# A four-layer graph network kernel: the norm's later steps in the last graph pass, and the value product in the attention passes, moved one unit later

## The diff under test

In the last graph pass VectorE does `inner_norm` of unit n-2 in unit n, and no longer that of n-1. The second `rstd` on GpSimd, `normed` on ScalarE, the load of the residual rows and the store follow one unit later than before. The third tile of the next group's transposed rows is made in the first unit of a group and no longer in the second, on TensorE, ScalarE and GpSimd, and GpSimd takes the low parts of the tiles one by one. The first graph pass runs the same function, so that the rows and the store change place there as well; its `inner_norm` stays.

In the attention passes the value product and the output product are those of unit n-2, the value product right behind the scores of unit n; the transposed probabilities stay at n-1. The copy of the value product, its low part (or the division in layer 1), the residual, the norm, the row load and the store move one unit later with them. No arithmetic is added or left out.

```diff
@@ attention_pass, sync: the rows and the store
+            def rows(n, i, s):
+                if inside(n, units):
+                    if counted(n - 1):
+                        sp.wait_ge(dve_res if wo else pool_res, n - 1)
+                    sp.dma_start(xr[s % 2][:, :], src_u[i, s]).then_inc(s_xr[s % 2], 16)
...
+                    rows(n - 1, *((i, s - 1) if s else (i - 1, UNITS - 1)))
+                    store(n - 3, *((i, s - 3) if s == 3 else (i - 1, s + 1)))
...
@@ -335,7 +338,7 @@
             def group(i, pair, par):
                 for s in range(UNITS):
                     n, b = i * UNITS + s, s % 2
-                    rstd(n - 2, b)
+                    rstd(n - 3, 1 - b)
                     pool.wait_ge(dve_mx, n + 1)
                     if counted(2 * (n - 1)):
                         pool.wait_ge(pe_t, 2 * (n - 1))
@@ -344,19 +347,21 @@
                                             ALU.subtract).then_inc(pool_sub, 1)
                     value_bias(n, par, s)
                     if not wo:
-                        add_rows(n - 1, pair * 4 + 2 * par + (s - 1) // 2, (s - 1) % 2)
+                        add_rows(n - 2, pair * 4 + 2 * par + s // 2 - 1, b)
                         continue
-                    output_bias(n - 1, pair * 4 + 2 * par + (s - 1) // 2, (s - 1) % 2)
+                    output_bias(n - 2, pair * 4 + 2 * par + s // 2 - 1, b)
                     pool.wait_ge(dve_rinv, n + 1)
                     nc.gpsimd.tensor_tensor(pr[b][:, :, :], pr[b][:, :, :],
                                             st[b][:, 5, :].unsqueeze(2).to_broadcast([P, HEADS, NODES]),
                                             ALU.mult).then_inc(pool_p, 1)
 
             over_groups(pool, groups, group)
-            output_bias(units - 1, units // 2 - 1, 1)
-            if not wo:
-                add_rows(units - 1, units // 2 - 1, 1)
-            rstd(units - 2, 0)
+            for n in (units - 2, units - 1):
+                if wo:
+                    output_bias(n, n // 2, n % 2)
+                else:
+                    add_rows(n, n // 2, n % 2)
+                rstd(n - 1, 1 - n % 2)
             rstd(units - 1, 1)
 
         @block.tensor
@@ -502,25 +507,24 @@
             def group(i, pair, par):
                 for s in range(UNITS):
                     n = i * UNITS + s
-                    ppar, ps = (par, s - 1) if s else (1 - par, UNITS - 1)
+                    ppar, ps = (par, s - 2) if s >= 2 else (1 - par, s + 2)
                     scores(n, par, s)
+                    values(n - 2, ppar, ps)
                     fill(i, par, s, 0)
-                    probs_T(n - 1, ps % 2)
+                    probs_T(n - 1, 1 - s % 2)
                     fill(i, par, s, 1)
-                    values(n - 1, ppar, ps)
-                    if wo:
-                        fill(i, par, s, 2)
                     if s < UNITS - 1:
                         scores_may(n + 1, i, s + 1)
                     else:
                         scores_may(n + 1, i + 1, 0)
-                    if not wo:
-                        fill(i, par, s, 2)
-                    output(n - 1, ps % 2)
+                    output(n - 2, ps % 2)
+                    fill(i, par, s, 2)
 
             scores_may(0, 0, 0)
             over_groups(pe, groups, group)
+            values(units - 2, 1, UNITS - 2)
             probs_T(units - 1, 1)
+            output(units - 2, 0)
             values(units - 1, 1, UNITS - 1)
             output(units - 1, 1)
 
@@ -620,24 +624,20 @@
             def group(i, pair, par):
                 for s in range(UNITS):
                     n = i * UNITS + s
+                    values(n - 2, s % 2)
                     fill(i, par, s, 0)
                     probs_T(n - 1, (s - 1) % 2)
 
                     if s < 2:
                         fill(i, par, s, 1)
-                        values(n - 1, (s - 1) % 2)
                         exp(n, s % 2)
-                    elif s == 2:
+                    else:
                         exp(n, s % 2)
                         fill(i, par, s, 1)
-                        values(n - 1, (s - 1) % 2)
-                    else:
-                        exp(n, s % 2)
-                        values(n - 1, (s - 1) % 2)
-                        fill(i, par, s, 1)
                     fill(i, par, s, 2)
 
             over_groups(act, groups, group)
+            values(units - 2, 0)
             probs_T(units - 1, 1)
             values(units - 1, 1)
 
@@ -776,19 +776,21 @@
                 ni[0] = i
                 for s in range(UNITS):
                     n = i * UNITS + s
-                    count = pair * 4 + 2 * par + s // 2 - 1
-                    residual(n - 2, count, s % 2)
+                    count = pair * 4 + 2 * par + (s - 3) // 2
+                    residual(n - 3, count, 1 - s % 2)
                     softmax_max(n, par, s)
-                    normed(n - 2, count, s % 2)
+                    low_part(n - 2, s % 2)
+                    normed(n - 3, count, 1 - s % 2)
                     if s == 2:
                         edges(i + 1, pair + (1 if par else 0), 1 - par)
-                    low_part(n - 1, (s - 1) % 2)
                     softmax_sum(n, s)
                     fill(i, par, s)
 
             over_groups(dve, groups, group)
-            low_part(units - 1, 1)
-            for n in (units - 2, units - 1):
+            low_part(units - 2, 0)
+            for n in (units - 3, units - 2, units - 1):
+                if n == units - 2:
+                    low_part(n + 1, 1)
                 residual(n, n // 2, n % 2)
                 normed(n, n // 2, n % 2)
 
...
@@ -1008,18 +1014,21 @@
                 for s in range(UNITS):
                     n = i * UNITS + s
                     if ends:
-                        rstd(n - 2, s % 2, epst, 17, dve_mv2, pool_ve2, pool_rs2)
+                        rstd(n - 3, 1 - s % 2, epst, 17, dve_mv2, pool_ve2, pool_rs2)
                     left_right(n, s % 2, LEFT)
+                    if s == 0:
+                        rows_low(i + 1, 1 - par, (0,))
                     rstd(n - 1, (s - 1) % 2, epsi, 6, dve_mv, pool_ve, pool_rs)
                     left_right(n, s % 2, RIGHT)
                     if s < 2:
-                        rows_low(i + 1, 1 - par, ((0, 1), (2,))[s])
+                        rows_low(i + 1, 1 - par, (s + 1,))
                     for step in ((), (), (1, 2), (3,))[s]:
                         attention(i + 1, 1 - par, step)
 
             over_groups(pool, groups, group)
             rstd(units - 1, 1, epsi, 6, dve_mv, pool_ve, pool_rs)
             if ends:
+                rstd(units - 3, 1, epst, 17, dve_mv2, pool_ve2, pool_rs2)
                 rstd(units - 2, 0, epst, 17, dve_mv2, pool_ve2, pool_rs2)
                 rstd(units - 1, 1, epst, 17, dve_mv2, pool_ve2, pool_rs2)
 
@@ -1122,8 +1131,8 @@
                     else:
                         ppar, ps, ga[0] = 1 - par, UNITS - 1, 2 * i
                     project(n, i, par, s, LEFT)
-                    if s < 2:
-                        rows_T(i + 1, 1 - par, (2 * s,))
+                    if s == 0:
+                        rows_T(i + 1, 1 - par, (0,))
                     context(n - 1, ppar, ps)
                     project(n, i, par, s, RIGHT)
                     if s == 3:
@@ -1133,6 +1142,8 @@
                     if s == 1:
                         products(i + 1, 1 - par)
                     project(n, i, par, s, SELF)
+                    if s == 0:
+                        rows_T(i + 1, 1 - par, (2,))
 
             over_groups(pe, groups, group)
             ga[0] = 2 * groups
@@ -1209,11 +1220,11 @@
                 for s in range(UNITS):
                     n, b = i * UNITS + s, s % 2
                     left_right(n, b, LEFT)
-                    if s < 2:
-                        rows_T(i + 1, 1 - par, (2 * s,))
+                    if s == 0:
+                        rows_T(i + 1, 1 - par, (0,))
                     if s == 2:
                         attention(i + 1, 1 - par, 1)
-                    normed(n - 2, pair * 4 + 2 * par + s // 2 - 1, b)
+                    normed(n - 3, pair * 4 + 2 * par + (s - 3) // 2, 1 - b)
                     left_right(n, b, RIGHT)
                     if s == 0:
                         rows_T(i + 1, 1 - par, (1,))
@@ -1231,7 +1244,8 @@
             standardise(units - 1, 1)
             for n in (units - 2, units - 1):
                 relu(n, units // 2 - 1, n % 2)
-                normed(n, units // 2 - 1, n % 2)
+            for n in (units - 3, units - 2, units - 1):
+                normed(n, n // 2, n % 2)
 
         @block.vector
         def _(dve):
@@ -1360,7 +1374,10 @@
                     if s == 3:
                         attention(i + 1, 1 - par, 3)
                         attention(i + 1, 1 - par, 4)
-                    inner_norm(n - 1, pair * 4 + 2 * par + (s + 1) // 2 - 1, 1 - b)
```

(17 more changed lines are left out.)

## The computation

```python
def attention(x, bias, Wq, Wk, Wv, bv, Wo, bo):            # layers 0 and 3
    q, k, v = heads(x @ Wq.T), heads(x @ Wk.T), heads(x @ Wv.T + bv)
    p = softmax(einsum('bqhd,bkhd->bhqk', q, k) * scale + bias[:, None])
    return einsum('bhqk,bkhd->bqhd', p, v).reshape(b, n, h) @ Wo.T + bo

def layer(h, params):                                       # layer 2, twice
    u = einsum('bid,bjd->bij', h, h) / temper
    delta = softmax(u) * adjacency_matrix
    attn = delta / (sum(delta, axis=-1, keepdims=True) + 1e-10)
    hl, hs, hr = h @ wl.T + b_l, h @ ws.T + b_s, h @ wr.T + b_r
    ctx = (einsum('bij,bjd->bid', attn * upper, hl) + diagonal(attn)[..., None] * hs
           + einsum('bij,bjd->bid', attn * lower, hr))
    o = (ctx - mean(ctx)) / sqrt(var(ctx) + LN_EPS) * g + beta
    return relu(o)

x = layernorm(x + L0(x, adj, adj)); x = layernorm(x + L1(x, adj))
x = layernorm(x + L2(x, adj));      x = layernorm(x + L3(x, adj))
```

## The kernel as it stood

| | before |
|---|---|
| median of 3 runs | 2920.33 us (2918.25 to 2920.56) |
| profiled execution | 2920.63 us, its span 2918.9 us |
| TensorE busy | 2676.6 us (92%) |
| VectorE busy | 2204.6 us (76%) |
| GpSimd busy | 1906.2 us (65%) |
| ScalarE busy | 1441.8 us (49%) |

### Profiler output for the unedited kernel

How to read it: one execution, slowest core, us unless ns; L and a number is a source line. 1 busy time by engine, 2 the same in 40 slices (tenths; PEclk the granted TensorE clock), 3 DMA queues, 4 the chain that set the end, 5 groups by cost and what they waited for, 6 DMA issues and landing times. The chain is left out here.

```text
span 2918.9 us, 67000 instructions
## 1 busy us (share of the span) xinstructions
PE 2676.6 (92%) x22942; PEld 2351.3 (81%) x22942; DVE 2204.6 (76%) x3795; ACT 1441.8 (49%) x2968; POOL 1906.2 (65%) x2229
## 2 busy tenths in 40 slices
PE   7999999977999999599999888888887899999996
PEld 6888888866778778599999877777776688888885
DVE  4888888874777777577777667777777488888886
ACT  4555555535566666344444344444444455555553
POOL 2766766762666666577777567767776267766766
PEclk9999999988999999699999989999999999999998
DMA  3222222113222222312212132222221122222211
GB/s 108 70 67 68 66 66 68 55 42 96 78 76 81 81 76 63 99 53 68 64 55 67 56 102 71 69 68 71 69 68 48 57 70 67 68 66 68 66 58 39
DMA packets 179134, 200.54 MB, mean 69 GB/s; under 512 B 56516, under 2 KB 179016, under 8 KB 179016
## 3 DMA queue, kind: packets, MB, share of 16 engines
q1 hardware_dynamic: 179016, 198.99, 22.2%
HBM read 136.03 MB, written 62.91 MB: 68 GB/s over the span
## 5 line engine op out<-in xcount | busy, mean ns | idle before, releaser
L413 PE MATMUL l_ps_p<-l_xT,l_w 128*128 128x512 f32 x2592 | 677.5, 406 | 6.5 <-DVE l_xT L655 4.5
L1088 PE MATMUL l_ps_h<-l_w,l_hT 128*128 128x384 f32 x3456 | 678.9, 342 | 0.0
L1088 PEld LDWEIGHTS l_ps_h<-l_w,l_hT 128*128 128x128 f32 x3456 | 612.6, 191 | 2.6
L413 PEld LDWEIGHTS l_ps_p<-l_xT,l_w 128*128 128x128 f32 x2592 | 467.8, 189 | 110.7 <-issue 8.3
L342 POOL TENSOR_TENSOR l_pr<-l_sc,l_st 128x768 f32<-128x768 f32 x192 | 289.4, 1507 | 368.7 <-DVE l_st L693 341.1
L1178 ACT ACTIVATE l_hp<-l_hf 128x384 fp32r<-128x384 f32 x256 | 134.7, 526 | 474.5 <-DVE l_hf L1300 470.4
L312 POOL TENSOR_TENSOR v<-v,l_bvs 128x768 f32<-128x768 f32 x192 | 368.6, 1920 | 0.0
L999 POOL TENSOR_TENSOR l_hp<-l_hf,l_hp 128x384 fp32r<-128x384 f32 x256 | 272.0, 1062 | 134.4 <-ACT l_hp L1178 131.7
L407 PE MATMUL l_ps_p<-l_w,l_xT 128*128 128x384 f32 x1728 | 349.5, 347 | 7.6 <-ACT l_k L561 3.7
L574 ACT ACTIVATE v<-l_ps_p 64x192 f32<-64x192 f32 x768 | 250.5, 326 | 188.0 <-PE l_ps_p L407 179.1
L407 PEld LDWEIGHTS l_ps_p<-l_w,l_xT 128*128 128x128 f32 x1728 | 291.6, 188 | 27.3 <-issue 8.8
(11 more groups left out here) (129 smaller groups left out, 4761.1 us busy)
## 6 DMA issues: line engine op xcount, KB each, us to landing
rows<-l_yo SPq DMA_DIRECT2D x256, 192.0 KB, 1.9
l_xa<-rows SPq DMA_DIRECT2D x64, 768.0 KB, 5.0
l_xr<-rows SPq DMA_DIRECT2D x192, 192.0 KB, 2.4
l_xa<-in_x SPq DMA_DIRECT2D x16, 768.0 KB, 4.8
l_xr<-in_x SPq DMA_DIRECT2D x64, 192.0 KB, 2.4
out<-l_yo SPq DMA_DIRECT2D x64, 192.0 KB, 1.9
l_edge<-in_adj SPq DMA_DIRECT2D x80, 128.0 KB, 2.3
raw<-in_L_gnn_Wq SPq DMA_DIRECT2D x3, 576.0 KB, 5.8
```

The source lines that it names most:

```text
L413: last = nc.tensor.matmul(bank[:, :], W[m][:, l, t, o * P:(o + 1) * P], rows[:, r, t, :], start=c + t == 0, stop=c == 2 and t == KT - 1)
L1088: last = nc.tensor.matmul(ps_h[m][:, :D], hT[gpar][:, l, t, s * P:(s + 1) * P], W[m][:, r, t, :], start=c + t == 0, stop=m != SELF and c = ...
```

## Forecast, written ahead of the run

It took the last graph pass, with no engine saturated, to be paced by the inner norm's round trip: 1.33 us saved on each of 64 units is 85 us, attention passes nothing, giving 2835 us, range 2800 to 2870.

## On the chip

The edit saved 2.9% of the run time.

| | before | after |
|---|---|---|
| median | 2920.19 us (2918.25 to 2920.56) | 2834.64 us (2831.32 to 2838.05) |
| ratio to before | 1 | 0.9708 (0.9695 to 0.9720) |
| span of the profiled execution | 2918.9 us | 2829.6 us |

The page of the changed kernel: busy time, and the busy tenths of the same four rows in 40 slices of 71 us.

The account below looks back on a forecast made before the run.

Parts of the forecast that it names:

- all 85 us: Last graph pass: 1.33 us saved on each of 64 units; TensorE's floor of 6.8 us a unit would allow 130 us.
- The wait on VectorE goes: Last graph pass: VectorE's wait for the standardised rows, 68.1 us of 450, should vanish as it gets them a unit earlier.
- (450 - 68.1) / 51 = 7.5 us a unit: Last graph pass: unit length without VectorE's 68.1 us wait, for 51 units in 450 us, where a unit took 8.8 us.
- TensorE's wait for the transposed rows is a consequence: Last graph pass: TensorE's 41.3 us wait follows from late left and right parts behind the norm, so it isn't added.
- In a shorter unit more of them will overlap: Last graph pass: VectorE operations stretch beside GpSimd's, the same kind of addition taking 0.56 us and 1.52 us; counted against the saving.
- The earlier third tile helps TensorE a little: Graph pass: transposing the third row tile earlier helps TensorE a little; no size given, the 85 us kept.
- I count the attention passes as nothing together: Attention passes: value product no longer waits for probabilities, only some 10 us idle to win, against later draining; net nothing.
- Each pass drains one unit later: Attention passes: a cost of the two-unit lag at each pass's end, counted with the idle time to win as nothing together.
- The other side: Saturated attention passes: new order puts a 0.5 us wait into each of 192 units, 96 us, ending at 2931 us; slower 0.03.

## Review

### Why the prediction was right, and where its steps were not

**The main cause.** The kernel became 86 us faster because in the last graph pass VectorE no longer stands still, in every unit, for the round trip of the inner norm through GpSimd and ScalarE. The kernel before, with only that norm and the steps behind it done a unit later, took 2834.50 us against 2919.23 us, a ratio of 0.9706 (0.9690 to 0.9723); the full change gave 0.9708 (0.9695 to 0.9720). All the rest of the change together is worth nothing that the timed runs show. With the steps behind the norm moved (second power, final norm, store) but the norm left, the kernel took 2916.67 us in its one timed run and the pass 595.0 us, as before: GpSimd's 70 us wait for the second moments was idle time off the path.

**The time.** 2835 us was forecast and 2834.64 us measured. That it agrees to 0.4 us is in part luck, since the forecast put all 85 us into the last graph pass and nothing elsewhere. In the profiled executions that pass gave 74.1 us, the attention passes of layers 0 and 3 together 41.7 us, layer 1 took back 18.5 us and the first graph pass 8.0 us. The four effects outside the last graph pass make 15 us in these two executions. The kernel with the norm's shift alone lacks them, but its last graph pass took 516.1 us and not 521.8 us. So only 9 us lie between the two kernels' spans (2838.4 and 2829.6 us). The timed runs of each spread over 7 to 10 us, and the medians are equal (2834.50 and 2834.64 us).

**The wait on VectorE goes: right. Its sum, (450 - 68.1) / 51 = 7.5 us a unit, is right to 0.2 us because two errors cancel.** The sum took VectorE's wait for the standardised rows out of the unit's length and kept all other time on VectorE as it was. Over 56 units of the middle of the pass 500.45 us became 430.13 us, 8.94 and 7.68 us a unit. On VectorE the 70.3 us are made up so: the 78.2 us wait vanished; new waits for TensorE of 39.1 us came where 4.4 us had been (the first error); and VectorE's busy time fell from 387.6 to 359.1 us, by 28.5 us (the second). That makes 72 us; the rest lies in small rows. The saving was 1.26 us a unit where 1.33 us had been forecast for each of 64 units, and outside these 56 units the pass gained only 4 us more, 74.1 us in all.

**TensorE's wait for the transposed rows is a consequence: right.** With only the third tile moved, this wait (48.1 us over the 56 units) went as well, and they still took 494 us; instead TensorE's wait for GpSimd's low parts grew from 18.1 to 44.0 us. With only the norm moved it went without any help from the tile, and they took 424.74 us.

**"In a shorter unit more of them will overlap": wrong.** The prediction feared that VectorE operations stretch more beside GpSimd's. In sum they stretched less. VectorE's groups in those 56 units, with busy time and mean ns of one; first the kernel before:

```profile
L1326 DVE TENSOR_TENSOR l_c<-l_c,l_shift 128x384 f32<-128x384 f32 x56 | 64.3, 1148 | 1.9
...
L1331 DVE SCALAR_TENSOR_TENSOR l_c<-l_c,l_xr 128x384 f32<-128x384 f32 x56 | 48.7, 870 | 7.1 <-DVE l_c L1326 6.2
...
L1311 DVE TENSOR_TENSOR l_c<-l_ps_c,l_hs 128x384 f32<-128x384 f32 x56 | 30.8, 550 | 2.1 <-PE l_ps_c L1104 2.0
```

then the changed kernel:

```profile
L1345 DVE SCALAR_TENSOR_TENSOR l_c<-l_c,l_xr 128x384 f32<-128x384 f32 x56 | 54.2, 967 | 6.2 <-DVE l_c L1340 5.1
...
L1340 DVE TENSOR_TENSOR l_c<-l_c,l_shift 128x384 f32<-128x384 f32 x56 | 31.4, 560 | 1.9
L1325 DVE TENSOR_TENSOR l_c<-l_ps_c,l_hs 128x384 f32<-128x384 f32 x56 | 31.0, 553 | 20.9 <-PE l_ps_c L1113 20.9
```

The addition of the shift, with both inputs in SBUF, fell from 1148 to 560 ns, 33 us in all, while the sum with an input in PSUM kept its 550 ns in both. The residual step went the other way, from 870 to 967 ns, 5.5 us in all. What each of the 56 additions of the shift met can be read from the timeline. Before, 28 of them began behind GpSimd's subtraction for the low parts of the row tiles and took 1.53 us, 14 began behind its product with the adjacency and took 0.98 us, and 14 began ahead of its next subtraction and took 0.56 us. In the changed kernel all 56 took 0.56 us; GpSimd's operation on a whole tile came later, or only its power of one column ran. One of the 28, the kernel before from 1909.9 us:

```profile
1909.94 2.84 POOL L993 TENSOR_TENSOR l_hT<-l_hF,l_hT 128x512 fp32r<-128x512 f32 x2
...
1910.34 1.30 DVE L1324 TENSOR_TENSOR l_c<-l_c,l_gain 128x384 f32<-128x384 f32 x1 [2.31 <-ACT l_c L1193]
1911.68 1.52 DVE L1326 TENSOR_TENSOR l_c<-l_c,l_shift 128x384 f32<-128x384 f32 x1
```

And what followed one of the 14 that began ahead, at 1902.10 us, and took 0.56 us:

```profile
1902.50 2.88 POOL L966 TENSOR_TENSOR l_aT<-l_part,l_aT 128x512 fp32r<-128x512 f32 x2 [0.85 <-ACT l_aT L1172]
```

What decides is which operations meet and which of them begins first, not how short the unit is. The Trainium skill, page "SBUF — State Buffer", section "Who interferes with whom", says that a VectorE instruction with two SBUF inputs contends with a GpSimd instruction that reads SBUF and that the later one blocks, while one with at most one SBUF input outside the two-port modes does not contend; the 1148 and 550 ns above agree, and so do the 1.52 us behind GpSimd's subtraction and the 0.56 us ahead of it.

**TensorE's lost clock stands in no step of the prediction.** Part of TensorE's busy time was itself a consequence of its idling. Windows of the kernel before, around TensorE's 3.4 us wait for the row tile; the last three columns are the granted clock in parts of full speed, the DMA share and GB/s:

```profile
1914.00:1916.50 2.50, 0.00 (x0) 0.00 (x0) 2.29 (x5) 1.00 (x3) 1.42 (x5) 0.94 0.26 84
1916.50:1919.30 2.80, 2.74 (x48) 2.65 (x48) 1.00 (x4) 2.21 (x5) 2.64 (x7) 0.50 0.19 70
1921.00:1923.00 2.00, 2.00 (x13) 2.00 (x12) 1.65 (x5) 0.58 (x1) 0.04 (x1) 1.00 0.00 0
```

The 48 small products behind the wait ran at a granted clock of 0.50, which is 1.2 GHz, and took 2.83 us; in the changed kernel they follow without a wait, at 1.00 (2.4 GHz), and take 1.62 us:

```profile
1955.17:1956.79 1.62, 1.62 (x50) 1.55 (x49) 1.39 (x3) 0.74 (x2) 1.54 (x4) 1.00 0.22 81
```

Over the 56 units these products fell from 36.2 to 22.7 us, and TensorE's busy time by 21.9 us in all. What this is worth in time no run isolates: with the norm's shift alone the mean clock was 0.98 and TensorE busy for 397.2 us, against 1.00 and 390.9 us in the changed kernel, and yet the 56 units were shorter, 424.7 against 430.1 us. That the clock falls when TensorE idles and comes back with work is also what the Trainium skill, page "TensorE: Matmul & The Clock Gate", section "What's actually happening", states; this trace agrees.

**"The earlier third tile helps TensorE a little": half right, and worth nothing.** Alone it left the kernel at 2920.14 us (ratio 1.0003, 0.9994 to 1.0013): 5.9 us won in the last graph pass, 7.7 us lost in the first, where a group went from 27.34 to 27.9 us in a pass that keeps TensorE fully busy. Beside the norm's shift it no longer helps even the last pass: 521.8 us with it, 516.1 us without, each in one profiled execution.

**"I count the attention passes as nothing together": wrong, in the parts and in the sum.** The parts are -21.0, +18.5 and -20.7 us in the profiled executions, 23 us gained together. The step argued that TensorE, busy 98 to 99% of the time, had only some 10 us to give. Those were the 11 us idle in two windows; over the three whole passes the same shares make some 18 us, an estimate. And a busy TensorE is not one at its peak. Idle time of the weight loads in layer 0 from 100 to 580 us, the kernel before:

```profile
PEld l_ps_o L470 <- issue: 14.1, 38, 0.4
PEld l_ps_s L434 <- issue: 12.6, 51, 0.3
PEld l_ps_o L470 <- ACT l_pT L602: 6.0, 13, 0.5
PEld l_ps_t L447 <- issue: 5.3, 24, 0.3
```

and the changed kernel, every row of that view:

```profile
PEld l_ps_s L439 <- issue: 16.0, 52, 0.4
PEld l_ps_o L475 <- issue: 8.9, 52, 0.2
PEld l_ps_y L490 <- issue: 6.5, 24, 0.3
```

With 5.8 us in smaller rows the first sums to 43.8 us, the second to 31.4 us. Per group that is 3.5 and 2.4 us, 1.0 us apart, and a group became 0.9 us shorter. The match holds to about 0.2 us in the three other orders that were run: 43.9, 54.6 and 62.7 us of such gaps are 3.5, 4.4 and 5.1 us a group, in groups of 37.9, 38.7 and 39.4 us. That these gaps are the cause is read from the match of the sums; no run isolates them. What the runs do isolate is the order. Holding the value product back by two units while every engine keeps its old order gave 37.9 us a group against 37.8 us: the lag is worth nothing. New orders on all engines gave 36.9 us, VectorE's alone 38.7 us, TensorE's and ScalarE's alone 39.4 us.

Layer 1 has no output product to stand between the last two projections of a unit, so with the value product gone from there they follow each other directly. TensorE waits for ScalarE to empty the banks: between 680 and 1160 us, changed kernel,

```profile
PE l_ps_p L412 <- ACT l_k L565: 16.5, 14, 1.2
PE l_ps_p L418 <- ACT l_qT L559: 8.0, 24, 0.3
```

against 3.7 and 0.7 us before. With TensorE's and ScalarE's new order a group took 32.8 us whichever order VectorE had, with all old orders 31.3 us, and the waits agree: from 720 to 1160 us TensorE waited for ScalarE 22.3 us in the changed kernel and 24.6 us with VectorE's old order, but 2.4 us both in the kernel before and with all old orders. ScalarE's list is the same in both orders there, since it has no copy of the value product in layer 1. The +18.5 us of layer 1 therefore come from TensorE's new order. Undoing that order alone doesn't cure it, as VectorE's new order beside TensorE's old one took 34.2 us a group.

**"Each pass drains one unit later": no cost was seen.** From the last scores to the end of the pass it was 23.4 us before and 22.7 us after in layer 0, 23.7 and 24.2 us in layer 3, and the first group, which has less to do, became 2.8 us shorter in both.

**The other side came in one pass of three.** The prediction named 0.5 us of new waiting in each attention unit, ending at 2931 us. In layer 1 the new order did cost 0.3 us a unit over 64 units, the 18.5 us above. In layers 0 and 3 the orders fit and the units became shorter. With VectorE's order alone put back, a group of layers 0 and 3 took 39.4 us, 0.6 us a unit more than in the changed kernel, and the kernel 2908.9 us.

### What to carry to other kernels

In a pass where no engine is full, look for the engine that stands still in the middle of its own list for a round trip through others, and move the second half of that step to the next unit. Moved in time, VectorE's operations also met fewer of GpSimd's, and its busy time fell by 28.5 us in 500. Move the steps behind it along, but expect nothing of moving them alone. When a product is moved on one engine, move its consumer on the others to match: with the product held back two units, VectorE's new order alone cost 62 us against all old orders, TensorE's and ScalarE's alone cost 53 us, and all together gained 21 us. In the pass without the intervening product the same move was a loss.

### What was not expected of the hardware

- An addition of 128x384 with two SBUF inputs on VectorE took 0.56 us when it began ahead of GpSimd's subtraction and 1.52 us when it began behind one; its mean of 1148 ns over 56 units fell to 560 ns only by moving it in time.
- 48 small products took 2.83 us at a granted clock of 0.50 behind a 3.4 us wait, and 1.62 us at 1.00 without it.
- In layer 0 TensorE shows 477.9 us busy of 480 us before the change and 480.0 us after it, and yet a group takes 0.9 us less.
